# Adaptive-norm attention and expert block on eight cores: order of the work around the second norm

## The diff under test

SyncE issues `wmod_b` ahead of gate/up load 7. POOL waits for both parts of `h2_lo` before the two low parts of group 3. VectorE makes the shift and scale columns in two independent instructions that both read PSUM, where it copied all and then added one in place; their readers wait for both. TensorE does the gate rows behind the transposes of `xn2`.

```diff
@@ -181,7 +181,7 @@
         ident_zeroed, ident_ready, silu_c_done = sem("ident_zeroed"), sem("ident_ready"), sem("silu_c_done")
         cond_row_loaded, silu_row_done = sem("cond_row_loaded"), sem("silu_row_done")
         shift_a_ready, scale_a_summed, cols_a_done = sem("shift_a_ready"), sem("scale_a_summed"), sem("cols_a_done")
-        cols_b_ready, cols_b_copied, cols_b_done = sem("cols_b_ready"), sem("cols_b_copied"), sem("cols_b_done")
+        cols_b_ready, cols_b_done = sem("cols_b_ready"), sem("cols_b_done")
         rows_ready, rows_copied, gate_step, gates_done = sem("rows_ready"), sem("rows_copied"), sem("gate_step"), sem("gates_done")
         stats_done, aggr_done, var_done, half_ready = sem("stats_done"), sem("aggr_done"), sem("var_done"), sem("half_ready")
         rstd_done, xn_done = sem("rstd_done"), sem("xn_done")
@@ -323,11 +323,12 @@
             for n in range(DOWN_EARLY, DOWN_EARLY + 3):
                 load_gate_up(n)
             load_wvo(3)
-            for n in range(GU_EARLY, DOWN_EARLY):
+            for n in range(GU_EARLY, DOWN_EARLY - 1):
                 load_gate_up(n)
 
             sp.wait_ge(pt_ready, GH * (HG - 1))
             load_wmod(wmod_b[:], SHIFT_B, GATE_B, wmod_b_loaded)
+            load_gate_up(DOWN_EARLY - 1)
             for n in range(DOWN_EARLY, DOWN_EARLY + 3):
                 load_down(n)
             for n in range(DOWN_EARLY + 3, EG):
@@ -402,6 +403,8 @@
             low(2, UP, early_lo_done)
             output_low(HG - 1)
             layernorm_rstd(KT, KT + 1, 3)
+
+            pool.wait_ge(h2_lo_done, DC)
             for part in range(GU_PARTS):
                 low(SPLIT - 1, part, early_lo_done)
 
@@ -538,7 +541,7 @@
                 high(SPLIT - 1, part)
 
 
-            act.wait_ge(cols_b_done, 1)
+            act.wait_ge(cols_b_done, 2)
             for c in range(DC):
                 act.wait_ge(xt2_act_ready, c + 1)
                 nc.scalar.activation(h2_hi[:, c, :], gate_bank[c][:, 0:P], ACT.Identity, scale=cols_b[:, DC + c, 0:1],
@@ -595,13 +598,6 @@
                 nc.vector.scalar_tensor_tensor(out=h[:, 0, c * DIM:(c + 1) * DIM], in0=wmod_scale_a[:, c, :], scalar=1.0,
                                                in1=silu_row[:], op0=ALU.mult, op1=ALU.mult,
                                                accum_out=cols_a[:, DC + c:DC + c + 1]).then_inc(scale_a_summed, 1)
-
-            def columns(src, dst, ready, copied, done):
-
-                dve.wait_ge(ready, 1)
-                nc.vector.tensor_copy(dst[:].rearrange("p m r -> p (m r)"), src).then_inc(copied, 1)
-                dve.wait_ge(copied, 1)
-                nc.vector.tensor_scalar(dst[:, DC:2 * DC, :], dst[:, DC:2 * DC, :], 1.0, None, ALU.add).then_inc(done, 1)
 
             def qk_low(g):
                 for c in range(DC):
@@ -744,8 +740,11 @@
             nc.vector.tensor_copy(x1[:], out_bank[:, 0:DIM]).then_inc(x1_done, 1)
             dve.wait_ge(x1_done, 1)
             normalise(KT, KT + 1, 3, lambda t: x1[:], lambda t: xn2[:])
-            columns(head_bank[:, 0:2 * DC * 2], cols_b, cols_b_ready, cols_b_copied, cols_b_done)
-            dve.wait_ge(cols_b_done, 1)
+            dve.wait_ge(cols_b_ready, 1)
+            both = head_bank[:, 0:4 * DC].rearrange("p (m r) -> p m r", r=2)
+            nc.vector.tensor_copy(cols_b[:, 0:DC, :], both[:, 0:DC, :]).then_inc(cols_b_done, 1)
+            nc.vector.tensor_scalar(cols_b[:, DC:2 * DC, :], both[:, DC:2 * DC, :], 1.0, None, ALU.add).then_inc(cols_b_done, 1)
+            dve.wait_ge(cols_b_done, 2)
             for c in range(DC):
                 dve.wait_ge(xt2_dve_ready, c + 1)
                 nc.vector.tensor_scalar(h2[:, c, :], ht_bank[c][:, 0:P], cols_b[:, DC + c, 0:1], cols_b[:, c, 0:1],
@@ -1038,13 +1037,13 @@
 
             pe.wait_ge(o_half_lo_done, 2)
             columns(head_bank, wmod_b, 2, wmod_b_loaded, cols_b_ready)
-            gate_rows(gate_b_bank, wmod_b[:, 2])
 
 
             pe.wait_ge(xn_done, KT + 1)
             for c in range(DC):
                 for banks, ready in ((gate_bank, xt2_act_ready), (ht_bank, xt2_dve_ready)):
                     nc.tensor.transpose(banks[c][:, 0:P], xn2[:, c * P:(c + 1) * P], ident[:]).then_inc(ready, 1)
+            gate_rows(gate_b_bank, wmod_b[:, 2])
 
             def route():
                 pe.wait_ge(router_loaded, 16)
```

## The computation

```python
mod = (_silu(c) @ wmod).reshape(2, 6, 1, -1)
sa, ca, ga, sb, cb, gb = (mod[:, i] for i in range(6))
ga, gb = clamp(ga), clamp(gb)                    # |gate| at least 0.25, sign kept
h = _layernorm(x) * (1 + ca) + sa
x = x + ga * attention(h, Wqkv, Wout)            # 16 heads of 128, batch 2, 512 tokens, width 256
h = _layernorm(x) * (1 + cb) + sb                # the second norm
x = x + gb * experts(h, ...)                     # 64 experts of width 96, top 8 by a router
```

## Where the time went without the edit

| what | value |
|---|---|
| time, median of 2 runs | 182.1 us (181.34 to 182.86) |
| the profiled execution's own time | 175.3 us |
| its span, slowest core (core 4) | 173.8 us, mean granted clock 0.940 |
| its span, fastest core (core 1) | 167.8 us, mean granted clock 0.999 |
| spans of cores 0, 2, 3, 5, 6, 7 | 171.4, 169.7, 169.6, 171.6, 169.6, 169.0 us |
| busy on core 4: PE, DVE, ACT, POOL | 92%, 51%, 48%, 33% |
| core 1: 16 column matmuls | 1.84 us |
| core 1: POOL, two low parts of group 3 | from 99.77 us, 3.69 us |
| core 1: columns plus one, on VectorE | from 101.95 us, 1.54 us |
| core 1: first `h2_hi` instructions begin | 103.64 us |
| core 4: POOL, last low part of group 2 ends | 93.40 us |

### Profiler output for the unedited kernel

How to read it: one execution, slowest core, us unless ns; L and a number is a source line. 1 busy time by engine, 2 the same in 40 slices (tenths; PEclk the granted TensorE clock), 3 DMA queues, 4 the chain that set the end, 5 groups by cost and what they waited for, 6 DMA issues and landing times.

```text
span 173.8 us, 3066 instructions; the slowest of 8 cores (167.8 to 173.8 us)
## 1 busy us (share of the span) xinstructions
PE 159.4 (92%) x904; PEld 144.4 (83%) x904; DVE 88.2 (51%) x208; ACT 83.1 (48%) x150; POOL 56.6 (33%) x44
## 2 busy tenths in 40 slices
PE   6429999999999999999999939999999999999992
PEld 6329988788898889988888838999999999999981
DVE  0074255597136810584253260669996788832212
ACT  0221367665556661757452230399656666523220
POOL 1011037545797999266089081000000000000000
PEclk9955799999999999999999975699999999999999
DMA  2999999999829700299960899999300000000000
GB/s 32 151 352 302 333 342 314 338 341 322 308 56 274 218 2 0 59 270 304 303 214 2 251 289 306 326 351 344 135 0 0 2 4 2 0 0 0 4 0 30
DMA packets 8048, 29.89 MB, mean 172 GB/s; under 512 B 992, under 2 KB 1504, under 8 KB 7520
## 3 DMA queue, kind: packets, MB, share of 16 engines
q1 hardware_dynamic: 8032, 29.69, 54.8%
HBM read 29.56 MB, written 0.13 MB: 171 GB/s over the span
## 4 chain that ended last, share of the span: by engine, by line
PE 67%; DMA 18%; POOL 4%; issue 4%; DVE 3%; SPq 1%; ACT 1%; DVEq 0%; POOLq 0%; ACTq 0%
PE bank L1097 12%; DMA wvo<-wvo 8%; PE bank L1070 7%; PE bank L1079 7%; PE bank L1071 7%; DMA wmod_b<-wmod 5%; DMA x_own<-x 4%; PE bank L868 4%; PE bank L852 4%; PE bank L817 3%; PE bank L828 3%; PE bank L1090 3%; PE bank L819 3%; PE bank L818 3%; PE bank L835 2%
## 5 line engine op out<-in xcount | busy, mean ns | idle before, releaser
L476 ACT ACTIVATE we_hi<-gu 128x768 fp32r<-128x768 f32 x32 | 25.3, 845 | 1.3 <-PE bank L974 1.3
L1070 PE MATMUL bank<-we_hi,h_hi 128*128 128x384 f32 x64 | 25.5, 398 | 0.1
L790 DVE SCALAR_TENSOR_TENSOR hidden<-bank,kept,silu_g 128x96 f32<-128x96 f32 x64 | 15.8, 309 | 15.4 <-PE bank L1079 13.3
L1097 PE MATMUL bank<-down,ht 128*128 128x256 f32 x96 | 23.2, 379 | 0.0
L1071 PE MATMUL bank<-we_lo,h_hi 128*128 128x384 f32 x64 | 21.9, 342 | 0.0
L777 DVE TENSOR_TENSOR we_lo<-gu,we_hi 128x768 fp32r<-128x768 f32 x24 | 21.8, 948 | 0.0
L345 POOL TENSOR_TENSOR probs<-probs,row_inv 128x512 f32<-128x512 f32 x16 | 16.5, 1044 | 10.6 <-DVE row_inv L620 10.5
L1097 PEld LDWEIGHTS bank<-down,ht 128*128 128x128 f32 x96 | 17.8, 189 | 1.7
L555 ACT ACTIVATE ht<-bank 128x384 f32<-128x384 f32 x16 | 7.9, 493 | 23.3 <-PE bank L1090 23.3
L1079 PE MATMUL bank<-we_hi,h_lo 128*128 128x384 f32 x64 | 16.8, 344 | 0.0
L624 DVE TENSOR_TENSOR pt_lo<-bank,pt_hi 128x512 fp32r<-128x512 f32 x16 | 10.7, 687 | 7.6 <-ACT pt_hi L439 7.6
(11 more groups left out here) (116 smaller groups left out, 285.8 us busy)
## 6 DMA issues: line engine op xcount, KB each, us to landing
gu<-experts SPq DMA_DIRECT2D x16, 768.0 KB, 12.6
down<-experts SPq DMA_DIRECT2D x16, 384.0 KB, 12.0
wqk<-wqk SPq DMA_DIRECT2D x8, 512.0 KB, 10.7
wvo<-wvo SPq DMA_DIRECT2D x4, 1024.0 KB, 14.3
wmod_b<-wmod SPq DMA_DIRECT2D x1, 768.0 KB, 8.6
x_rest<-x SPq DMA_DIRECT2D x1, 384.0 KB, 9.0
wmod_scale_a<-scale_a SPq DMA_DIRECT2D x1, 256.0 KB, 8.3
wmod_shift_a<-wmod SPq DMA_DIRECT2D x1, 256.0 KB, 8.6
```

The source lines that it names most:

```text
L476: nc.scalar.activation(we_hi[n % SPLIT][:, part, :], gu[GU_PLACE[n]][:, part, :], ACT.Copy).then_inc(we_hi_done[part], 1)
L790: nc.vector.scalar_tensor_tensor(out=hidden[n % 2][:, part], in0=up_bank[n % 2][:, part], scalar=kept[:, ex:ex + 1], in1=silu_g[n % 2][:, ...
L1070: nc.tensor.matmul(bank_cols, h2_hi[:, c, :], we_hi[n % SPLIT][:, part, cols], start=(c == 0), stop=False)
L1097: last = nc.tensor.matmul(down_bank[:, 0:DIM], ht[n % 2][:, k, :], down[n][:, k * DIM:(k + 1) * DIM], start=(n == 0 and k == 0), stop=(n = ...
```

## Measured

New time over old: 0.975, so faster.

| | before | changed |
|---|---|---|
| time, median (range) | 178.6 us (173.11 to 183.41, 10 runs) | 170.2 us (169.56 to 178.79, 12 runs) |
| the profiled execution's own time | 175.3 us | 170.69 us |
| its spans, slowest and fastest core | 173.8 and 167.8 us | 169.2 and 166.0 us |

The ratio is 0.975, with a 95% interval of 0.9705 to 0.9795: faster. It compares undisturbed runs only, which is why it is nearer to 1 than the quotient of the two medians; the runs of before alone spread over 10 us, and the two of them that were known ahead of the prediction (182.1 us) lay high.

What follows compares the result with a forecast made beforehand. TensorE was taken to bound the kernel before and after the second norm and to be held up between; of 6.9 us gained on the slowest core 5.2 were counted, from 182.1 to 176.9 us, range 174.2 to 180.2.

Steps and rivals of the forecast that it cites:

- 2.1 us for every core: Second norm to expert group 0: group 0 begins at 102.1 instead of 104.24 us on core 1, the fastest.
- the early load of the modulation weights: Ahead of the second norm's columns: weights land well before 99 us instead of 102.48 on core 4; 3.3 us there.
- up to 1.5 from its clock: Expert group 0 on core 4: if the core keeps its full clock, the group gives back up to 1.5 us.
- The hold-up itself: VectorE beside POOL's low parts: normalisation falls from 1.86 to 0.42 us, and the in-place addition of 1.54 us shrinks.
- Two terms behind the statistics: TensorE between normalisation and expert group 0: transposes take 0.63 us and gate rows 1.11.
- The sum of 3.93 us: From the second norm's statistics to group 0: 1.77 us to the normalisation, 0.42 for it, 0.63 transposes, 1.11 gate rows.
- one core still to lose it for a while: Second norm to experts: one core still loses its clock for a while, so 5.2 of 6.9 us are counted.
- The rival to the forecast: Columns and transposes: clock falls, stays at half through group 1 or 2, adds about 2 us, 184 us; no separate chance.

## Looking back

### Why the prediction was right in direction and wrong in number and in its main cause

What was forecast: 176.9 us (174.2 to 180.2), 5.2 us or 2.9% faster. The sum had 2.1 us for every core, mostly from VectorE no longer held up by GpSimd (POOL), and 4.8 us more for core 4, the slowest of the traced run: 3.3 from the early load of the modulation weights and up to 1.5 from its clock. Of these 6.9 us it counted 5.2. What came: 170.2 us, ratio 0.975 (0.9705 to 0.9795), 2.5% faster.

**The level was wrong.** The forecast took 5.2 us from 182.1, the median of two runs. Ten runs of the kernel before ranged from 173.1 to 183.4 us, and its profiled execution, known ahead, took 175.3. The range was laid around the two runs alone, and the measured time lies below it. The same 5.2 us taken from 175.3 gives 170.1, close to the 170.2 that was measured, but partly by luck: 2.5% of 175.3 is 4.4 us, and the parts did not come as they were summed. In the two traces group 0 began 4.8 us sooner after the statistics on core 4 (9.36 to 4.57 us, 5.4 forecast) and 1.5 sooner on core 1 (6.10 to 4.57, 2.1 forecast).

**The main cause was mis-assigned.** The sum gave the larger part of core 4's gain to the early load and what hung on it. The runs that tell the parts apart were all made on one chip, on which the kernel before took 179.0 and 179.5 us. Alone, in the kernel before, the early load moved nothing: 179.2 against 179.0 us, although no core waited for the load any more. The main cause of the measured gain is that POOL no longer works on the low parts of expert group 3 while VectorE normalises: that wait alone, one line in the kernel before, took the time from 179.5 to 175.1 us, where the whole change on the same chip reached 174.5. With the whole change but without that wait it was 178.5 (177.6 leaving out one run of 191.7).

The trace of before already showed why. Core 3 waited 1.52 us for the load, and still began expert group 0 6.13 us after the norm's statistics began, when cores that did not wait for the load took 6.04 to 6.10. On it (timeline, PE, then DVE) TensorE did columns, rows and transposes and stood idle again, since VectorE was later still, and with it the scaling on ScalarE that needs its columns:

```profile
101.28 1.92 PE L828 MATMUL bank<-silu_c,wmod_b 128*128 128x2 f32 x16 [1.52 <-DMA wmod_b<-wmod]
...
104.01 0.60 PE L1047 MATMUL bank<-ident,xn 128*128 128x128 f32 x4
106.00 0.42 PE L1070 MATMUL bank<-we_hi,h_hi 128*128 128x384 f32 x1 [1.39 <-ACT h_hi L544]
...
101.65 1.85 DVE L591 TENSOR_SCALAR xn<-x,mean_var,rstd 128x256 f32<-128x256 f32 x1 [0.47 <-POOL rstd L371]
...
103.68 1.56 DVE L604 TENSOR_SCALAR cols_b<-cols_b 128x4 f32<-128x4 f32 x1
```

A late load of that size was hidden behind the hold-up of VectorE. Core 4, which waited 3.10 us, stuck out (9.36 us from the statistics to group 0). Cores 0 and 7, which waited 1.53 and 2.50 us and lost their clock while the columns or transposes ran, did so less (7.19 and 6.63 us). The two parts are therefore not additive: with POOL's wait alone in the kernel before, cores whose load was about a microsecond late began group 0 up to 6.5 us after the statistics where others took 3.35. So the early load is worth nothing by itself and something behind the wait: the whole change with the gate rows in their old place had a ratio of 0.967 (173.1 to 179.0 us), POOL's wait alone 0.975 (175.1 to 179.5); the two differ in the early load and the columns, and were measured on the same chip in two sets of runs. In their traces all eight cores of the first began group 0 after 3.35 us, and of the second the four that did not wait for the load.

**The hold-up itself was sized rightly.** The forecast had the normalisation fall from 1.86 to 0.42 us and the addition of 1.54 us shrink, because POOL would start later. The normalisation took 0.41 us in the changed kernel, and the addition 0.15. What POOL holds up here is a VectorE instruction whose operands lie in SBUF: with POOL at work beside it the normalisation took 1.81 us from SBUF and 0.54 from PSUM, and reading from PSUM in place of making POOL wait gave 174.8 us, the same as the whole change (174.5) within 0.2%. The Trainium skill, on its page "SBUF — State Buffer", section "Who interferes with whom", says that VectorE's fast modes, which a `tensor_scalar` can enter, share a port pair with GpSimd and that the second to come is blocked for the whole instruction of the first. By that rule the trace agrees. On core 4 of the kernel before POOL's two low parts took 1.8 us each, the first from 101.26 to 103.1, and the normalisation, begun 0.14 us behind it, ended at 103.21 (timeline, POOL and DVE):

```profile
101.26 3.63 POOL L366 TENSOR_TENSOR we_lo<-gu,we_hi 128x768 fp32r<-128x768 f32 x2
101.40 1.81 DVE L591 TENSOR_SCALAR xn<-x,mean_var,rstd 128x256 f32<-128x256 f32 x1 [0.47 <-POOL rstd L371]
```

**Two terms behind the statistics were too small, since the clock fell.** The sum of 3.93 us from the statistics to group 0 took the gate rows at 1.11 and the transposes at 0.63 us, at full clock, and one core still to lose it for a while; before the change six of the eight had lost it there. At full clock the stretch was 3.48 us (two cores), less than forecast, since group 0 begins before the last gate row's modelled end. But six of eight cores lost the clock around the 0.77 us between columns and transposes and needed 4.57 us, with the transposes at 1.09 and the rows at 1.91, and group 0 began at half clock. Filling that gap kept the clock: with the gate rows put back between the columns and the transposes all eight cores then kept a granted clock of 1.00, began group 0 after 3.35 us, reached the experts' first SiLU after 7.1 us instead of 8.9, and the kernel took 173.1 us, where the change as it is took 174.5 on the same chip (0.967 and 0.972 of the kernel before). The rows behind the transposes, the change's last part, thus give back half to one per cent. The forecast counted their 1.11 us on the path but did not see that in their old place they were free, because TensorE waited for the normalisation anyway; nor that without them it would lose its clock while it waited, which made the stretch 4.57 us in place of 3.48.

**The rival to the forecast** (the clock falls through columns and transposes and stays at half for a group or two, 184 us) happened in its first half. It did not undo the gain, because before the change the clock fell there too, and on core 4 stood near half up to 112 us, against 105 after: 10.84 us from statistics to first SiLU at the median of before, 8.68 after.

**Open.** The share of the early load in the measured pair is not settled. On the chip of the experiments no core is seen to wait over 1.7 us for the load; in the trace of before of the result core 4 waited 3.10 us, and the early load alone was not run beside it. An estimate from the spans of that trace: without core 4 (173.8 us) the slowest core was at 171.6 us, so this load alone could have given at most 2.2 of the 4.6 us between the slowest spans before and after. Open too is why the clock fell as it did. With the early load alone, seven of eight cores took 61.0 to 62.7 us from the first SiLU to the end, where the medians of the changed kernels were 59.8 to 60.4. On these seven cores the clock was still at half behind the first SiLU, or stood at 0.81 later among the experts, or both. From the statistics to the end the median core took 72.3 us with the early load alone and 68.8 with the whole change on the same chip; the 3.5 us between them are more than the 2.5 us by which a core at full clock is held up less (9.84 against 7.32 us from statistics to first SiLU, one such core in each), so part of the gain is clock.

### What to carry to other kernels

A wait that ends last on the slowest core is not yet the cause: look at another core of the same run on which that wait is shorter, and see whether the next stage begins any earlier relative to a common starting point. Before POOL is given work beside a short critical stretch of VectorE, look for instructions there that take a multiple of their twins' time (1.86 against 0.41 us for the same size); either let POOL start later (about 3 us here, at no cost), or let VectorE read from PSUM. And before work is moved off a chain on TensorE, ask whether it was filling a wait: here the gate rows in front of the wait were free and the clock held, and behind it they took time and the clock fell on most cores.

### What the runs showed of the hardware

- A VectorE instruction with both operands in SBUF ran 4.4 times as long (1.81 against 0.41 us) while POOL subtracted 768-wide tiles, one of four columns 9 times as long (1.55 against 0.17), and the same operations from PSUM took 0.54 and 0.15. The Trainium skill's page "SBUF — State Buffer", section "Who interferes with whom", counts an instruction with two SBUF inputs among the blocked when GpSimd reads SBUF. The traces agree: `h2_lo` took 1.79 us for two beside POOL against 0.55, and the router's masking, which the change moved under POOL's work, 0.86 us on core 4 against 0.23 before, off the path.
- TensorE went from its full level (2.4 GHz) to its lower one (1.2 GHz, granted 0.50) on six cores behind 1.84 us of two-column matmuls and 0.77 us of idle time, and stayed at its full level on the other two; with 1.11 us of 256-column matmuls in that gap it stayed at 1.00 on all eight.
- On the chip of the experiments the clock also stood between its two levels, at a mean of 0.81, in every one of the seven traces: for stretches of attention on all eight cores, and in four of the kernels among the experts too, on two to four cores. In the two traces of the result no core had it in attention, with the same matmuls. With the early load alone, 128x384 matmuls took 0.37 us at 0.81 instead of 0.34. Windows of its core 4 (us, PE busy (instructions), granted clock, DMA share, GB/s):

```profile
125.00:130.00 5.00, 5.00 (x27) 0.81 0.11 42
140.00:150.00 10.00, 10.00 (x59) 1.00 0.01 2
```

  What brought it on was not looked into. The Trainium skill's page "TensorE: Matmul & The Clock Gate", section "Seeing it yourself", tells of a limit at 13/16 of the clock once three cores of a die run dense matmuls. 13/16 is 0.81, so the level agrees; why it came in these traces and not in the two of the result, no run here shows.
